# Softmax division moved behind the product with V, with reciprocal rows spread by the sync engine's queue and work exchanged between POOL and DVE

## What was changed

The probabilities stay unnormalised through the transposes and the product with V. One reciprocal per head (128 x 4) replaces four of 128 x 1; the sync queue writes it to a DRAM row, waits for that write, and reads the row back to all partitions (`r_bc`). DVE multiplies the head's product by it out of PSUM (`head_norm`), and POOL, in place of ACT and DVE, makes the two parts of the result (`split_head`), except for the last pair. The sum of the bias terms moves from DVE (four fused operations per expert) to POOL (four scalings and one addition). "out" moves from step 3 to step 5, the three "qk" projections of pair it+2 now all stand in steps 5 to 7 of iteration it, and POOL's and the sync queue's orders change accordingly.

```diff
+    recip_dram = nc.dram_tensor("recip_rows", (HEADS, QB, P), F32).ap()
+    recip_rows = recip_dram.rearrange("h t p -> h (t p)")
...
-            return [[("qk", 3 * (it + 1) + 2)] + hidden[0:1],
+            more_qk = [("qk", 3 * (it + 2) + k) for k in range(3)] if it + 2 < PAIRS else [None] * 3
+            jobs = [([] if it else [("qk", 5)]) + hidden[0:1],
                     [("pv", 2 * it - 1)] if it else [],
                     hidden[1:2] + ([("v", v)] if more_v else []),
-                    hidden[2:3] + ([("out", it - 1)] if it else []),
+                    hidden[2:3],
                     hidden[3:4],
-                    [("pv", 2 * it)] + ([] if it else [("gates", 0)]),
-                    ([("v", v + 1)] if more_v else []) + ([("qk", 3 * (it + 2))] if it + 2 < PAIRS else []) + [("y_first", it)],
-                    [("y_second", it)] + ([("qk", 3 * (it + 2) + 1)] if it + 2 < PAIRS else [])][u]
+                    ([("out", it - 1)] if it else []) + [("pv", 2 * it)] + ([] if it else [("gates", 0)]) + more_qk[0:1],
+                    ([("v", v + 1)] if more_v else []) + more_qk[1:2] + [("y_first", it)],
+                    [("y_second", it)] + more_qk[2:3]][u]
+            return [job for job in jobs if job]
...
+            def store_recip(head):
+                sp.wait_ge(rec_done, head + 1)
+                sp.dma_start(recip_dram[head].rearrange("t p -> p t"), rinv[:, head % 4, :], allow_slow_non_contiguous=True
+                             ).then_inc(r_out, 16)
+
+            def load_recip(head):
+                sp.wait_ge(r_out, 16 * (head + 1))
+                if head:
+                    sp.wait_ge(o_norm, head)
+                sp.dma_start(r_bc[:, :], recip_rows[head:head + 1, :].to_broadcast([P, NQ])).then_inc(ld_r, 16)
...
+                nxt = it + 1 < PAIRS
                 if it + 2 < PAIRS:
                     load_wqk(it + 2)
+                if it:
+                    load_wu(it)
+                    load_w2(it)
+                if nxt:
+                    spread(it + 1, 0)
+                store_recip(2 * it)
+                if it:
+                    load_gates(it + 1)
+                if it:
+                    dup_o(2 * it - 1)
+                load_recip(2 * it)
                 if it + 1 < NX:
                     load_w1(it + 1)
-                if it:
-                    load_w2(it)
-                    load_wu(it)
                 if it % 2 and it // 2 + 2 < GROUPS:
                     load_wv(it // 2 + 2)
-                if it:
-                    load_gates(it + 1)
-                    dup_o(2 * it - 1)
-                if it + 1 < PAIRS:
-                    spread(it + 1, 0)
-                if it + 1 < PAIRS:
+                if nxt:
                     spread(it + 1, 1)
                 if it == 0:
                     sp.wait_ge(gT_sb, 1)
@@ -376,8 +400,11 @@
                     sp.wait_ge(gT_out, 16)
                     load_gates(0)
                     load_gates(1)
-                if it + 1 < PAIRS:
+                store_recip(2 * it + 1)
+                if nxt:
                     dup_o(2 * it)
+                load_recip(2 * it + 1)
+            sp.wait_ge(t_ready, chunk_no(UNITS - QB + 1))
...
+            def add_bias_part(e):
+
+                pool.wait_ge(w2_lo_done, e + 1)
+                for f in range(FB):
+                    c = w2_raw[:, P * f:P * (f + 1)]
+                    nc.gpsimd.tensor_scalar(c, c, rb1[:, FB * e + f:FB * e + f + 1], 1.0, ALU.mult, ALU.mult).then_inc(c_scaled, 1)
+                pool.wait_ge(c_scaled, FB * (e + 1))
+                if e:
+                    pool.wait_ge(c_added, e)
+                v = csum[:, :, :].rearrange("p f h -> p (f h)")
+                nc.gpsimd.tensor_tensor(v, v, w2_raw[:, :], ALU.add).then_inc(c_added, 1)
...
-            def normalise(unit):
-                pool.wait_ge(rec_done, unit + 1)
-                v = prb[slot_of(unit)][:, :]
-                nc.gpsimd.tensor_scalar(v, v, rinv[:, unit % 8:unit % 8 + 1], 1.0, ALU.mult, ALU.mult).then_inc(norm_done, 1)
-
+            def split_head(head):
+                pool.wait_ge(o_norm, head + 1)
+                if head >= 2:
+                    pool.wait_ge(out_ready, head // 2)
+                nc.gpsimd.tensor_scalar(o_1[:, head % 2, :], o_n[:, :], 1.0, 1.0, ALU.mult, ALU.mult).then_inc(o_hi, 1)
+                pool.wait_ge(o_hi, head + 1)
+                nc.gpsimd.tensor_tensor(o_2[0:HD, head % 2, :], o_n[0:HD, :], o_1[0:HD, head % 2, :].bitcast(F32), ALU.subtract
+                                        ).then_inc(o_lo, 1)
...
-            for unit in range(AHEAD - 1):
-                normalise(unit)
             split_wv(1)
             for it in range(PAIRS):
                 nxt = it + 1 < PAIRS
-                for u in range(STEPS):
-                    unit = STEPS * it + u
-                    if unit + AHEAD - 1 < UNITS:
-                        normalise(unit + AHEAD - 1)
-                    if u == 0 and nxt:
-                        split_qk(3 * (it + 1) + 1)
-                    if u == (1 if it else 0) and nxt:
-                        split_qk(3 * (it + 1) + 2)
-                    if u == (3 if nxt else 1):
-                        split_w2(it)
-                    if u == 4 and it + 2 < PAIRS:
-                        split_wqk(it + 2)
-                    if u == (5 if nxt else 4):
-                        split_wu(it)
-                    if u == 6 and nxt:
-                        split_w1(it + 1)
-                    if u == 7 and it % 2 and it // 2 + 2 < GROUPS:
-                        split_wv(it // 2 + 2)
-                    if u == 7 and it + 2 < PAIRS:
-                        split_qk(3 * (it + 2))
+                if it == 0:
+                    split_qk(4)
+                    split_qk(5)
+                split_w2(it)
+                if it:
+                    split_head(2 * it - 1)
+                if it + 2 < PAIRS:
+                    split_wqk(it + 2)
+                add_bias_part(it)
+                split_wu(it)
+                if nxt:
+                    split_w1(it + 1)
+                    split_head(2 * it)
+                if it % 2 and it // 2 + 2 < GROUPS:
+                    split_wv(it // 2 + 2)
+                if it + 2 < PAIRS:
+                    for k in range(3):
+                        split_qk(3 * (it + 2) + k)
...
-                nc.scalar.activation(v, v, ACT.Exp, bias=nmax[:, m], scale=-1.0, accum_out=rsum[:, m]).then_inc(exp_done, 1)
+                head, slot = unit // QB, slot_of(unit)
+                v, m = prb[slot][:, :], slice(unit % 8, unit % 8 + 1)
...
-            def head_hi(head):
-                act.wait_ge(o_ready, head + 1)
-                if head >= 2:
+            def last_pair_hi(head, half):
+                act.wait_ge(o_norm, head + 1 + int(head == HEADS - 1 and half is HALVES[1]))
+                if head == HEADS - 2:
                     act.wait_ge(out_ready, head // 2)
-                nc.scalar.activation(o_1[:, head % 2, :], ps[:, head_bank(head), :], ACT.Copy).then_inc(o_hi, 1)
+                nc.scalar.activation(o_1[:, head % 2, half], o_n[:, half], ACT.Copy).then_inc(o_hi, 1)
...
-            def row_recip(unit):
-                dve.wait_ge(exp_done, unit + 1)
-                m = slice(unit % 8, unit % 8 + 1)
-                nc.vector.reciprocal(rinv[:, m], rsum[:, m]).then_inc(rec_done, 1)
+            def head_recip(head):
+                dve.wait_ge(exp_done, QB * (head + 1))
+                nc.vector.reciprocal(rinv[:, head % 4, :], rsum[:, head % 4, :]).then_inc(rec_done, 1)
...
-            def head_lo(head):
-                dve.wait_ge(o_hi, head + 1)
-                rows = slice(0, HD if head // 2 < PAIRS - 1 else P)
-                nc.vector.tensor_tensor(o_2[rows, head % 2, :], ps[rows, head_bank(head), :], o_1[rows, head % 2, :].bitcast(F32),
-                                        ALU.subtract).then_inc(o_lo, 1)
+            def head_norm(head):
+                dve.wait_ge(o_ready, head + 1)
+                dve.wait_ge(ld_r, 16 * (head + 1))
+                if head:
+                    dve.wait_ge(o_lo, head)
+                nc.vector.tensor_tensor(o_n[:, :], ps[:, head_bank(head), :], r_bc[:, :], ALU.mult).then_inc(o_norm, 1)
+
+            def last_pair_lo(head, half):
+                dve.wait_ge(o_hi, head + 1 + int(head == HEADS - 1 and half is HALVES[1]))
+                nc.vector.tensor_tensor(o_2[:, head % 2, half], o_n[:, half], o_1[:, head % 2, half].bitcast(F32), ALU.subtract
+                                        ).then_inc(o_lo, 1)
...
-                for f in range(FB):
-                    nc.vector.scalar_tensor_tensor(out=csum[:, f, :], in0=w2_raw[:, P * f:P * (f + 1)],
-                                                   scalar=rb1[:, FB * e + f:FB * e + f + 1], in1=csum[:, f, :],
```

(103 more changed lines are left out.)

## The computation

```python
dot = jnp.einsum('bqhd,bkhd->bhqk', q * scale, k * scale)
att = jax.nn.softmax(jnp.where(causal, dot, -jnp.inf), axis=-1)
attn = jnp.einsum('bhqk,bkhd->bqhd', att, v).reshape(bs, n, h * hd) @ w_u + b_u
...
full = relu(xn @ W1_e + b1_e) @ W2_e + b2_e            # for each of 8 experts e
c = jnp.einsum('ef,efh->eh', jax.nn.relu(b1), W2) + b2
output = jnp.sum(scores * (sel_full - c_sel + c.sum(axis=0)), axis=2)
return x + attn + (xn0 + output)      # attn reads xn0 = layernorm(x); the experts read xn = layernorm(xn0) * gamma + beta
```

## Where the time went without the edit

| | us |
|---|---|
| median time of 2 runs | 253.44 (253.34 to 253.54) |
| profiled execution, its own time | 256.36 |
| its span on the slowest core (core 5) | 254.6 |
| spans of the 8 cores | 246.2 to 254.6 |
| granted clock of core 0, core 5 | 0.986, 0.946 |
| busy PE, DVE, ACT, POOL (core 5) | 221.6, 207.6, 174.4, 169.5 |

### Profiler output for the unedited kernel

How to read it: one execution, slowest core, us unless ns; L and a number is a source line. 1 busy time by engine, 2 the same in 40 slices (tenths; PEclk the granted TensorE clock), 3 DMA queues, 4 the chain that set the end, 5 groups by cost and what they waited for, 6 DMA issues and landing times.

```text
span 254.6 us, 4089 instructions; the slowest of 8 cores (246.2 to 254.6 us)
## 1 busy us (share of the span) xinstructions
PE 221.6 (87%) x1239; PEld 186.8 (73%) x1239; DVE 207.6 (82%) x487; ACT 174.4 (69%) x359; POOL 169.5 (67%) x216
## 2 busy tenths in 40 slices
PE   6398959899499996999699995999789995998995
PEld 6277747789397884978598784878678684778894
DVE  2968999999759985798949985799858985799983
ACT  2367878789736895659926895659926796549931
POOL 3739856999746994759855996658864793537320
PEclk9779999999979997999979997999979998999999
DMA  5519159332934159151843239231851439220201
GB/s 132 161 36 192 43 104 187 116 119 84 208 80 128 57 102 207 44 155 32 187 105 94 94 77 218 57 119 38 161 139 32 136 62 218 52 76 27 63 4 41
DMA packets 16086, 26.66 MB, mean 105 GB/s; under 512 B 2204, under 2 KB 6976, under 8 KB 16064
## 3 DMA queue, kind: packets, MB, share of 16 engines
q1 hardware_dynamic: 16064, 26.40, 43.1%
HBM read 10.12 MB, written 0.28 MB: 41 GB/s over the span
## 4 chain that ended last, share of the span: by engine, by line
POOL 30%; PE 22%; DVE 20%; issue 11%; DMA 9%; ACT 5%; SPq 3%; POOLq 0%; DVEq 0%
POOL prb L475 10%; DMA k_c<-k_hi 7%; PE ps L987 7%; POOL k_lo L470 5%; PE ps L957 5%; DVE prb L724 4%; DVE csum L762 4%; DVE pT_lo L736 3%; SPq L327 3%; POOL q_lo L470 3%; POOL k_hi L468 3%; PE ps L967 3%; ACT prb L581 2%; DMA xs<-x 2%; POOL w_lo L445 2%
## 5 line engine op out<-in xcount | busy, mean ns | idle before, releaser
L475 POOL TENSOR_SCALAR prb<-prb,rinv 128x1024 f32<-128x1024 f32 (+1 forms) x64 | 55.0, 861 | 59.0 <-DVE rinv L730 58.9
L581 ACT ACTIVATE prb<-prb,nmax 128x1024 f32<-128x1024 f32 (+1 forms) x64 | 53.1, 830 | 20.1 <-DVE nmax L724 19.8
L724 DVE CUSTOM_DVE_ANT_0 prb<-ps,mask 128x1024 f32<-128x1024 f32 (+1 forms) x64 | 52.0, 814 | 16.1 <-PE ps L957 15.9
L589 ACT ACTIVATE pT_hi<-ps 128x256 fp32r<-128x256 f32 (+1 forms) x96 | 46.5, 520 | 22.1 <-PE ps L967 22.0
L736 DVE TENSOR_TENSOR pT_lo<-ps,pT_hi 128x256 fp32r<-128x256 f32 (+1 forms) x96 | 53.9, 589 | 5.8 <-ACT pT_hi L589 5.5
L967 PE MATMUL ps<-ident,prb 128*128 128x128 f32 x320 | 46.8, 277 | 4.4 <-DVE pT_lo L736 3.6
L967 PEld LDWEIGHTS ps<-ident,prb 128*128 128x128 f32 x320 | 37.4, 142 | 13.8 <-issue 7.3
L957 PE MATMUL ps<-k_hi,q_zd 128*128 128x256 f32 (+1 forms) x96 | 31.5, 384 | 15.9 <-DMA k_c<-k_hi 15.2
L987 PE MATMUL ps<-pT_hi,vv 128*128 128x256 f32 (+2 forms) x120 | 42.0, 365 | 0.0
L987 PE MATMUL ps<-pT_lo,vv 128*128 128x256 f32 (+2 forms) x120 | 39.9, 352 | 0.0
L957 PEld LDWEIGHTS ps<-k_hi,q_zd 128*128 128x128 f32 x96 | 17.5, 196 | 21.4 <-DMA k_c<-k_hi 18.0
(11 more groups left out here) (144 smaller groups left out, 470.4 us busy)
## 6 DMA issues: line engine op xcount, KB each, us to landing
w_raw<-w SPq DMA_DIRECT2D x16, 256.0 KB, 2.7
q_zd<-q_hi SPq DMA_DIRECT2D x15, 256.0 KB, 3.3
k_c<-k_lo SPq DMA_DIRECT2D x15, 256.0 KB, 4.0
k_c<-k_hi SPq DMA_DIRECT2D x15, 256.0 KB, 4.5
g_bc<-gate_rows SPq DMA_DIRECT2D x9, 256.0 KB, 3.4
q_zd<-q_lo SPq DMA_DIRECT2D x16, 128.0 KB, 3.3
o<-o SPq DMA_DIRECT2D x14, 128.0 KB, 2.3
wqk_raw<-w_qk SPq DMA_DIRECT2D x8, 128.0 KB, 3.0
```

Source lines behind the costliest of these rows:

```text
L475: nc.gpsimd.tensor_scalar(v, v, rinv[:, unit % 8:unit % 8 + 1], 1.0, ALU.mult, ALU.mult).then_inc(norm_done, 1)
L581: nc.scalar.activation(v, v, ACT.Exp, bias=nmax[:, m], scale=-1.0, accum_out=rsum[:, m]).then_inc(exp_done, 1)
L589: nc.scalar.activation(pT_view(pT_hi[head % 2], unit, c), chunk_view(unit, c), ACT.Copy).then_inc(t_hi, 1)
L724: nc.vector.tensor_tensor_reduce(prb[slot_of(unit)][:, :], score_view(unit), mask[:, NK - n:NK], 1.0, MASKED, ALU.add, ALU.min, nmax[:, m] ...
```

## Measured

Run time went up by 67.6%.

| | before | after |
|---|---|---|
| median time, us | 254.64 (10 runs, 253.34 to 257.41) | 429.0 (11 runs, 423.87 to 433.31) |
| ratio to before | | 1.676 (95% interval 1.666 to 1.686) |
| spans of the 8 cores, us | 246.2 to 254.6 | 419.4 to 429.0 |
| granted clock, by core | 0.936 to 0.986 | 0.769 to 0.790 |

The account below looks back on a forecast made before the run. The prediction took PE to bound the pair loop, with one gap per pair waiting for the spread of k_c. Its sum, 253.4 - 12 (gap) - 3 (shorter chain) + 1 (end) = 239.4, gave 240 us, range 232 to 249.

Parts of the forecast that it names:

- the price of the store: Reciprocal's trip through DRAM in the sync queue: no term in the sum; store and load put near 4 us each.
- The sum: Whole kernel: 253.4 - 12 - 3 + 1 = 239.4 us.
- the gap before the scores: PE waits for the spread of k_c six times, 15.2 us in all; earlier splits should remove about 12.
- a shorter chain: Normalisation leaves every unit's chain; an estimated 3 us off.
- 1 at the end: The last head's extra multiplication and second pass add about 1 us.
- strongest way to the other side: Sync queue: store before load delays spreads and duplicate, longer gap per pair, about 262 us; slower by over 2%: 0.09.
- about 8 forecast: POOL: 55.0 us of normalisation leaves, near 27 of splits and near 20 of bias work come; falls about 8.
- about 20 forecast: DVE: 17.8 us of bias sums leave; its work falls by about 20 us.
- hold ACT's staging buffers: POOL's tail of splits after step 5 could hold these buffers and eat part of the gain; no size or own chance.

## Looking back

### Why the prediction was wrong

The prediction was 240 us with a range of 232 to 249; the kernel took 429.0 us where it had taken 254.6.

**The main cause.** Each head's 512 reciprocals are written to DRAM as 512 pieces of 4 bytes, since the row is stored across the order of its source. Three such stores followed in the trace landed 17.6 to 21.0 us after their issue; in the one counted packet by packet about 10 us of it came after the last piece had been moved. The transfers issued behind it in the queue come late with it. With the trip through DRAM taken out (and the division with it) the kernel took 232.8 us; with the stores there but awaited by nobody 367.9 (one run); with the wait in the sync engine's queue 429.0. So of the 196 us that the trip costs, 135 come with the stores and loads themselves and 61 with the wait. Fourteen such stores of idle data, added to the kernel before and never awaited, cost 105 us; the same 4-byte pieces sent to SBUF cost nothing measurable (ratio 1.001), and neither did the same bytes sent to DRAM in 16-byte pieces (1.005, at most 1.011). What is slow is the store to DRAM in 512 pieces of 4 bytes: not so many pieces wherever they go, not the bytes and not a store to DRAM in general.

**The step that failed: the price of the store.** The sum took 12 us off for the gap before the scores and 3 for a shorter chain, added 1 at the end, and put the trip of the reciprocals through DRAM at nothing, without a reason. The trip cost 196 us. The prediction's strongest way to the other side did name it, but priced the store and the load at "near 4 us each", about what a spread takes (4.5 us for k), whose pieces are long. The store took 17.6 to 21.0 us, four to five times that. This rival had the right mechanism in part (the queue in order, the store before the load, spreads and duplicates late) but stood at 262 us, 167 us too low and with no working shown, and any slowdown over 2% had a chance of 0.09. The sign to look at was in the diff: the store's target is `rearrange("t p -> p t")` with the flag for slow, non-contiguous access, and no row of the trace before held a transfer of such short pieces, so the price was not known and should not have been borrowed from another shape. The nearest one, the gate rows, is stored from a tile that PE had first transposed.

On this, the Trainium skill, in "DMA: Bandwidth & Descriptors", section "Rules for kernel authors", says of a strided last dimension that it becomes one descriptor per element and should be made contiguous. The trace agrees: packets under 512 bytes rose from 2204 to 10908, which is 544 for each of the 16 stores and their loads. The Trainium skill, in the same page's section "Specifications", says that below 512 bytes a transfer is done as read-modify-write. No run here shows that mechanism; the 16-byte pieces, which are under that size too, cost nothing measurable while nobody waited for them.

**A second part of that step: the rival saw only the wait.** It let the stores do harm only by holding up the issue of what stands behind them. Without the wait the kernel still took 367.9 us: expert weights landed 14.7 us after issue instead of 3.9. In the kernel before with fourteen such stores added, a duplicate of a head issued 16 us behind a store landed in 8.6 us, one issued 30 us behind the last store in 2.3, as without any. The Trainium skill, in the same page's section "Latency and other measured facts", gives the access latency of DRAM as 0.2 us on average and 2 us at high load, and calls the round trip of the receipt the main part of a transfer's fixed cost. The trace agrees that the time lies between the last packet and the semaphore, but here it is about 10 us, and the measurement decides.

**What held.** The gap before the scores was the limit beside PE's own work: in the kernel before, PE waited 15.2 us for the spread of k in six gaps, and without the trip none of these waits is left. The sum, which left the trip out, came to 239.4 us; the kernel without the trip took 232.8. Without the trip busy time was lower by 8.7 us on POOL (about 8 forecast) and by 20.4 us on DVE (about 20 forecast). The gain was larger than forecast, 22 us and not 14. The profiles say where the rest lies. PE's idle time on the slowest core fell from 33.0 to 17.8 us, by 15.2, which is what the forecast took off for the gap and the shorter chain together (12 and 3); on core 0 it fell by 15.0. On top of it PE's busy time for the same 1239 products fell from 221.6 to 211.8 us, at a granted clock of 0.946 before and 0.975 without the trip (core 0: from 214.7 to 209.2, at 0.986 and 0.999). For the clock the sum had no term.

**What was not the cause.** The prediction also feared that POOL, which now splits q and k in one long tail at the end of a pair, would hold ACT's staging buffers. In the changed kernel ACT did wait for these splits, 12.3 us in five waits; without the trip none of these waits is left, so they come from the trip and not from the new order.

**What is left open.** With 16-byte pieces, and the strided read that goes with them, the changed kernel takes 268.8 us, still 6% above before and 36 us above the kernel without the trip. Such stores were harmless to the kernel before when not awaited, so the likely rest is the wait (30.5 us in the queue), the 16 loads of 256 KB behind it, and the strided multiplication, 0.39 us longer for each head; no run tells these apart. Also open is whether the number of the pieces, their length or their order in the row makes the 4-byte store slow, and whether it would be as slow with fewer than eight cores at it: in the kernel before with the added stores, unawaited, one pair of cores took 292 and 299 us and the others 345 to 356.

### What to carry to other kernels

Price a transfer by its pieces and its target, not by its bytes alone. The same 2 KB to DRAM, awaited, took 17.6 to 21.0 us in 4-byte pieces and 6.6 in 16-byte pieces; unawaited, 9.6 us (on the core least held up) and 2.6. Taking the wait off the 4-byte store helped only in part (from 429.0 to 367.9 us). Storing in the order of the source and letting the reader take the strided view brought the kernel from 429.0 to 268.8 us, still 6% above the kernel before. That a store which must land before the next issue should not stand ahead of the loads that the compute engines need follows from the waits in the queue (168.2 us in all); another place for it was not tried.

### What the runs showed of the hardware that was not expected

- A store of 512 pieces of 4 bytes to DRAM had moved its last packet by about 264 us and was complete at 274.08, with the DMA engines idle (share 0.00) over most of that gap. With 16-byte pieces it was mostly 1 to 3 us from the last packet to the issue of the load. Added to the kernel before, the 4-byte pieces landed in 9.6 us in DRAM (median of core 6) and in 2.1 us in SBUF.
- Transfers behind such a store are late even though they touch neither its source nor its target: the duplicate of a head, SBUF to SBUF, went from 2.3 to 9.5 us (median). The delay reaches far: on the slowest core a duplicate issued 16 us behind such a store landed 8.6 us after its issue.
- What such stores cost differs from core to core in one execution: 292.0 and 299.2 us on one pair, 345.2 to 355.6 on the others.
- The gaps cost clock as well: between 245.0 and 252.7 us, with PE nearly idle, the granted clock was 0.50, 1.2 GHz of 2.4, and the mean over a core's run, 0.94 to 0.99 before, was 0.77 to 0.79. PE's busy time for the same 1239 products rose from 221.6 to 246.8 us, and without the trip it was 211.8.
